# Attention with post-layernorm and an fp8-rounded dense layer: output normalised before it is turned, moved by DMA, and wider stack loads

## The chip, the cores and the metric

The kernel runs on one core of one Trainium2 chip. The metric is the device time of one execution in microseconds; three timed runs gave 2614.53, 2616.61 and 2621.35 us, median 2616.61. Engines are called PE (TensorE; PEld its weight loads), ACT (ScalarE), DVE (VectorE), POOL (GpSimd) and SP (SyncE, which here issues all DMAs).

## The reference

Sixteen sequences of 1024 tokens, 256 wide, go through one block:

```
qkv  = x @ (sigma_qkv / s(W_qkv) * W_qkv)           # s: one power iteration from u
q, k, v in 16 heads of 16
att  = softmax(where(causal, q k^T / 4, -big))
x    = layernorm(x + (att v) @ (sigma_proj / s(W_proj) * W_proj))
x_dq = float8_e4m3(clip(x / input_scale, -448, 448)) * input_scale
x    = layernorm(x + x_dq @ (weight_fp8 * weight_scale)^T + bias)
```

Layernorm has no weights and eps 1e-5. The rounding to fp8 makes the first layernorm's output sensitive, so q and k are kept to float32 accuracy as three bf16 parts each.

## The kernel before

**Batches and groups.** A batch is one sequence, a group is four heads (`HG`), so there are 64 groups. Queries are handled in two halves of 512 columns, c = 1 (the later tokens) first. A group has twelve steps (`STEPS`): eight key tiles for c = 1, four for c = 0. In a step PE makes transposed scores of four heads (L829), ACT takes their exponentials (L946), POOL masks the diagonal block (L1133), and two steps later PE multiplies by v (L848) into one PSUM bank: 32 rows per head, 16 of output and then rows of sums, since v is widened by ones.

**Exact scores.** q and k lie in DRAM (`scratch_qk`) as three bf16 parts, written by the projection. `load_stacks` (L581) brings them to SBUF in six blocks of 16 rows each, pairs of parts whose products count: 12 DMAs per group, into one of three stack buffers, two groups ahead. Row maxima are subtracted in the matmul itself: three more rows of the q stack hold the shift of each query and three of the k stack hold -1. While group u runs, the maxima of group u + 1 are made: "max" jobs on PE (L861) and DVE (L1025, L1030), POOL splits the maxima into three bf16 parts (L1150 to L1157), a "shift" job turns them on PE (L870), DVE copies them (L1045), and SP moves them, one DMA per head, into the q stack (L754). There is a shift job for each half; that for c = 1 is needed at the first scores of the next group.

**Output.** When a half's values are done, ACT evacuates the bank (L953, `a_out_t`). The "out" job has PE turn it in four fp32 transposes (L877) into a bank; DVE takes reciprocals of the sums (L1050) and multiplies (L1055, `a_out_n`); SP stores it to DRAM (L761, `scratch_out`).

**Projection and finish.** Beside the attention of a batch, the projection of the batch after next ("p_" events: q and k parts L886, L959, L1063, L963, L1161; v L891) and the finish of the batch before ("f_" events) are woven in. The finish of a half loads the stored output (L731, `f_o`), turns it in two jobs of four fp32 transposes (L898), copies it (L974, `f_ot`), projects it (L906), adds x (L1071), makes layernorm statistics (L1083, L1088, then POOL's L1166 to L1174), scales (L979), rounds to fp8 by DVE and POOL steps (L984, L1093, L1097, L1101, L1185, L1189), turns x_q (L914), multiplies (L924), adds (L1078), and normalises and stores (L996, L798).

**Order.** One list of events, the same for all engines, sets the order: each engine goes through it and does its part. `group_events` lays the scores, values and evacuations of a group, and puts jobs between the scores where the share of job costs spent meets the share of step costs spent; `attention_jobs` lists the jobs with their costs. `weave` puts the slots of projection and finish (one PE job each, with what follows it on the other engines) at the "gap" events, two a step. Max, shift and out jobs rotate over three PSUM banks, the woven jobs all use a fourth. SP goes through the same list, so a wait of one of its events holds all DMAs behind it; the same is true of POOL. At the beginning of each group ("begin") SP issues the loads of the group after next, when the scores of the group that used the buffer are done.

## Time and profile before

| | us |
|---|---|
| timed runs, median (lowest to highest) | 2616.61 (2614.53 to 2621.35) |
| the profiled execution's own time | 2609.78 |
| its span, first to last instruction | 2608.1 |

Mean granted TensorE clock over the span: 0.978 of full speed. DMA queue of the kernel: 257872 packets, 272.06 MB, 53.4% of the time of 16 engines. Busy times of an engine are the union of its instructions; matmul ends are modelled, so two matmuls that follow each other overlap in the record, and what a job costs PE is read from its start to the start of the next. A wait row gives who waited, for whom, the total, how many times and the longest. A busy engine that waits for another in most gaps is not the bound, whatever its share.

### The profile page before, as it was taken

The page shows a single profiled execution, that of the slowest core. Times are in us where ns is not written, and L with a number is a line of the kernel's source. Part 1 is how long each engine was busy: PE and PEld are TensorE (multiplying, and loading weights), DVE is VectorE, ACT ScalarE, POOL GpSimd, SP SyncE. Part 2 cuts the span into 40 slices and gives each one's busy share as a digit, 9 for nine tenths or more (in the row PEclk, how much of TensorE's full clock was granted, in tenths as well). Part 3 has the DMA queues.
Part 4 walks back from the last instruction along what each step waited for, and adds up shares of the span by engine and source line. Part 5 has one row for each costly group of instructions (what it writes and reads, how often), then busy time and mean ns, then how long its engine had stood idle before and what let it go on. Part 6 is the DMA issues. An engine that isn't in the chain of part 4 may idle for free.

```text
span 2608.1 us, 51150 instructions
## 1 busy us (share of the span) xinstructions
PE 2454.3 (94%) x16660; PEld 1207.0 (46%) x16660; DVE 2041.9 (78%) x6823; ACT 1855.4 (71%) x4292; POOL 983.9 (38%) x1810
## 2 busy tenths in 40 slices
PE   4499999999999999999999999999999999999994
PEld 3244444444444445444444444444444444443333
DVE  2477788788888888888888888888888888888753
ACT  3177777777777777777777777777777777777672
POOL 1122244443334434334443433444343344424243
PEclk8899999999999999999999999999999999999996
DMA  2656545645664664566466456546646654655301
GB/s 87 132 108 107 119 90 118 131 81 126 112 123 92 121 131 78 128 114 121 92 123 131 76 129 114 117 92 127 129 74 133 108 122 92 120 99 74 77 16 61
DMA packets 258137, 275.33 MB, mean 106 GB/s; under 512 B 87248, under 2 KB 187856, under 8 KB 257872
## 3 DMA queue, kind: packets, MB, share of 16 engines
q1 hardware_dynamic: 257872, 272.06, 53.4%
q8 instruction: 134, 2.20, 0.4%
q14 instruction: 131, 1.07, 0.2%
HBM read 169.74 MB, written 100.66 MB: 104 GB/s over the span
## 4 chain that ended last, share of the span: by engine, by line
PE 66%; DVE 14%; ACT 7%; POOL 5%; issue 3%; DMA 2%; SPq 0%; ACTq 0%; DVEq 0%; POOLq 0%
PE a_pv L848 16%; PE a_s L829 16%; PE a_bank L861 13%; PE a_bank L886 6%; DVE a_masked L1025 5%; PE a_bank L906 4%; PE a_bank L891 4%; ACT a_probs L946 3%; PE a_bank L924 3%; DVE p_left L1063 2%; DVE a_row_part L1030 2%; POOL f_xq L1189 2%; PE a_bank L877 2%; POOL f_scaled L1185 2%; PE a_bank L870 1%
## 5 line engine op out<-in xcount | busy, mean ns | idle before, releaser
L946 ACT ACTIVATE a_probs<-a_s 128x512 f32<-128x512 f32 (+3 forms) x3072 | 1404.7, 494 | 446.1 <-PE a_s L829 422.8
L1025 DVE CUSTOM_DVE_ANT_0 a_masked<-a_bank,w_causal 128x128 f32<-128x128 f32 (+3 forms) x2048 | 901.4, 485 | 159.5 <-PE a_bank L861 156.9
L829 PE MATMUL a_s<-a_q,a_k 99*128 99x512 bf16 (+3 forms) x3072 | 992.9, 331 | 21.7 <-ACT a_probs L946 19.1
L861 PE MATMUL a_bank<-a_k,a_q 96*128 96x512 bf16 (+3 forms) x3072 | 790.1, 327 | 33.8 <-DMA a_q<-scratch_qk 22.6
L1030 DVE TENSOR_REDUCE a_row_part<-a_bank 128x1 f32<-128x512 f32 x1024 | 667.8, 683 | 131.3 <-PE a_bank L861 127.0
L1133 POOL TENSOR_SCALAR_AFFINE_SELECT a_probs<-a_probs 128x512 f32<-128x512 f32 x512 | 325.1, 635 | 898.1 <-ACT a_probs L946 898.1
L848 PE MATMUL a_pv<-a_probs,a_v 128*32 128x512 f32 (+3 forms) x6144 | 656.7, 499 | 5.2 <-POOL a_probs L1133 5.2
L829 PEld LDWEIGHTS a_s<-a_q,a_k 99*128 99x128 bf16 x3072 | 289.5, 97 | 645.6 <-ACT a_probs L946 476.3
L861 PEld LDWEIGHTS a_bank<-a_k,a_q 96*128 96x128 bf16 x3072 | 289.4, 98 | 228.2 <-issue 25.2
L886 PE MATMUL a_bank<-p_xt,w_qk 128*128 128x256 f32 x1024 | 274.7, 393 | 30.9 <-DVE p_left L1063 20.0
L1161 POOL TENSOR_TENSOR p_parts<-p_left,p_parts 128x256 bf16<-128x256 f32 x256 | 174.5, 683 | 307.7 <-ACT p_parts L963 307.6
L848 PEld LDWEIGHTS a_pv<-a_probs,a_v 128*32 128x32 f32 x6144 | 121.1, 108 | 223.1 <-issue 156.7
L886 PEld LDWEIGHTS a_bank<-p_xt,w_qk 128*128 128x128 f32 x1024 | 187.2, 195 | 73.9 <-DVE p_left L1063 24.5
L1063 DVE TENSOR_TENSOR p_left<-a_bank,p_parts 128x256 f32<-128x256 f32 x256 | 108.1, 422 | 130.1 <-ACT p_parts L959 129.0
L963 ACT ACTIVATE p_parts<-p_left 128x256 bf16<-128x256 f32 x256 | 106.5, 416 | 83.3 <-DVE p_left L1063 81.1
L959 ACT ACTIVATE p_parts<-a_bank 128x256 bf16<-128x256 f32 x256 | 98.5, 385 | 93.7 <-PE a_bank L886 68.2
L906 PE MATMUL a_bank<-w_proj,f_ot 128*128 128x256 f32 x512 | 136.6, 392 | 6.0 <-ACT f_ot L974 6.0
L891 PE MATMUL a_bank<-w_v,p_xt 128*128 128x256 f32 x512 | 133.6, 384 | 1.4 <-DVE p_left L1063 1.3
L924 PE MATMUL a_bank<-w_ffn,f_xqt 128*128 128x256 bf16 x768 | 109.5, 282 | 2.7 <-ACT f_xqt L988 2.5
L906 PEld LDWEIGHTS a_bank<-w_proj,f_ot 128*128 128x128 f32 x512 | 97.3, 195 | 30.5 <-issue 6.5
L1083 DVE BATCH_NORM_STATS2 f_stats<-f_y 128x6 f32<-128x256 f32 x256 | 106.4, 418 | 0.0
L891 PEld LDWEIGHTS a_bank<-w_v,p_xt 128*128 128x128 f32 x512 | 91.7, 189 | 22.0 <-DVE p_left L1063 2.9
(92 smaller groups left out, 1877.6 us busy)
## 6 DMA issues: line engine op xcount, KB each, us to landing
scratch_qk<-p_parts SPq DMA_DIRECT2D x96, 512.0 KB, 5.9
a_k<-scratch_qk SPq DMA_DIRECT2D x384, 128.0 KB, 6.7
a_q<-scratch_qk SPq DMA_DIRECT2D x384, 128.0 KB, 7.2
p_xt<-batch_transposed SPq DMA_DIRECT2D x32, 512.0 KB, 5.1
scratch_v<-p_v SPq DMA_DIRECT2D x32, 512.0 KB, 3.4
a_vin<-scratch_v SPq DMA_DIRECT2D x64, 256.0 KB, 9.6
scratch_out<-a_out_n SPq DMA_DIRECT2D x128, 128.0 KB, 2.6
f_x<-L_attn_batch SPq DMA_DIRECT2D x32, 512.0 KB, 4.1
```

What stands on the lines that cost most here:

```text
L829: nc.tensor.matmul(s_ps[(HG * s + h) % S_BANKS][:, 0:cols], k_stack[buf][0:STACK, h, kt * P:(kt + 1) * P], q_stack[buf][0:STACK, h, first: ...
L848: last = nc.tensor.matmul(pv_ps[32 * h:32 * h + 32, at:at + cols], v_ones[u % 2][:, kt, h, :], probs[s % PROBS][:, h, 0:cols], start=kt == ...
L861: last = nc.tensor.matmul(into[:, i * n:(i + 1) * n], q_stack[buf][0:ROWS, h0 + i, qt * P:(qt + 1) * P], k_stack[buf][0:ROWS, h0 + i, k0:k ...
L886: last = nc.tensor.matmul(into[:, 0:COLS], W["qk"][:, c, g, :], p_x_t[h][:, c, cols], start=c == 0, stop=c == KC - 1)
L891: last = nc.tensor.matmul(into[:, 0:D], p_x_t[h][:, c, x * P:(x + 1) * P], W["v"][:, c, :], start=c == 0, stop=c == KC - 1)
L906: last = nc.tensor.matmul(into[:, 0:D], f_o_t[:, c, x * P:(x + 1) * P], W["proj"][:, c, :], start=c == 0, stop=c == KC - 1)
L924: last = nc.tensor.matmul(into[:, 0:D], x_qt[:, c, x * P:(x + 1) * P], W["ffn"][:, part, c, :], start=(c, part) == (0, 0), stop=(c, part) ...
L946: nc.scalar.activation(probs[s % PROBS][:, h, 0:cols], s_ps[(HG * s + h) % S_BANKS][:, 0:cols], ACT.Exp, scale=SCALE).then_inc(exp_done, 1)
L1025: last = nc.vector.tensor_tensor_reduce(out=masked[job.bank][:, i * cols:(i + 1) * cols], in0=from_bank[:, i * cols:(i + 1) * cols], in1=W ...
L1030: last = nc.vector.tensor_reduce(to, from_bank[:, 0:heads * cols].rearrange("p (h k) -> p h k", h=heads), AX.X, ALU.max)
L1133: nc.gpsimd.affine_select(out=block_, in_=block_, compare_op=ALU.is_ge, fill=0.0, base=0, pattern=[[0, HG], [1, P]], channel_multiplier=-1 ...
L1161: nc.gpsimd.tensor_tensor(part[:, 2], p_left[x % 2][:], part[:, 1], ALU.subtract).then_inc(p_lo_ready, 1)
```

## The change

The output is normalised while it is still turned (features in partitions), and goes to the finish by DMA from SBUF to SBUF, without transposes. For each half of a group, at fixed steps (`NORMALISE`): SP moves the four rows of sums, 4 x 512, into 128 x 16; DVE takes the reciprocal; SP stores it to DRAM and loads it again in four DMAs, each head's 512 values on 32 rows; POOL multiplies `a_out_t` by it in place; SP moves each head's 16 rows to their place in `f_ot`, which is now whole and double buffered. The "out" and "f_ot" jobs, their copies and loads are gone. ACT's evacuation now waits until the moves out of that buffer are done.

Stack loads are six per group: the rows of a stack are now ordered (feature, part), so that one DMA fills 48, 32 or 16 rows, with the four heads' 1024 columns contiguous in DRAM (the weights' columns are ordered feature, head for that). The shift moves are one per bf16 part instead of one per head. The slots of projection and finish are in another order, the steps of the finish chain lie in other slots, and the last steps of a batch's second half are carried into the next batch's first slots.

```
+NORMALISE = {9: [("sum_move", 0, 1)], 0: [("inverse", -1, 1)],
+             1: [("sum_move", -1, 0), ("inv_store", -1, 1)], 2: [("inv_load", -1, 1)],
+             3: [("inverse", -1, 0)], 4: [("normalise", -1, 1), ("inv_store", -1, 0)], 6: [("o_move", -1, 1), ("inv_load", -1, 0)],
+             8: [("normalise", -1, 0)], 10: [("o_move", -1, 0)]}
...
-    out.insert(MAXIMA_LATE + 3, Event("out", 0, 1, 0, 0.9, M_BANK))
-    out.insert(8, Event("out", -1, 0, 0, 0.9, M_BANK))
...
+        out += [Event(kind, u + du, c) for kind, du, c in NORMALISE.get(s, ()) if not (first and du < 0)]
...
-    slots = front0 + p0[:8] + front1[:2] + back0 + front1[2:] + p0[8:] + p1[:8] + back1 + p1[8:]
+    slots = front0 + p0 + back0 + front1 + p1 + back1
+    beside(slots, (carried, 0), (middle0, mid0_at), (after0, after0_at), (middle1, mid1_at))
...
+    row = 0
+    for part in range(3):
+        parts = 3 - part
+        rows = slice(row, row + parts * HD)
+        k_rows = S["qk"][b, g, 0:parts, GD:P, :].rearrange("t (d h) n -> d t (h n)", h=HG)
+        eng.dma_start(k_stack[rows, :, :], k_rows).then_inc(loaded, 16)
+        q_rows = S["qk"][b, g, part, 0:GD, :].rearrange("(d h) n -> d (h n)", h=HG)
+        eng.dma_start(q_stack[rows, :, :], q_rows.unsqueeze(1).to_broadcast([HD, parts, HG * N])
+                      ).then_inc(loaded, 16)
+        row += parts * HD
...
+                        for part in range(3):
+                            sp.dma_start(stack[ROWS + part:ROWS + part + 1, :, x * HALF:(x + 1) * HALF],
+                                         shift_t[x][part:3 * HG:3, :]).then_inc(shift_loaded[x], 16)
+                    if e.kind == "sum_move":
+                        sp.wait_ge(evacuated, 2 * group + 1 - x + 1)
+                        wait_past(sp, inv_ready, 2 * group - x)
+                        sp.dma_start(sums[x][:], out_t[x][HD:P:2 * HD, :]).then_inc(sums_moved[x], 16)
+                    if e.kind == "inv_store":
+                        sp.wait_ge(inv_ready, 2 * group + 1 - x + 1)
+                        sp.dma_start(S["inv"][group, x].rearrange("(p f) -> p f", p=P), inv_sum[x][:]
+                                     ).then_inc(inv_stored[x], 16)
+                    if e.kind == "inv_load":
+                        sp.wait_ge(inv_stored[x], 16 * (group + 1))
+                        wait_past(sp, normalised, 2 * group - x)
+                        for head in range(HG):
+                            sp.dma_start(inv_wide[x][2 * HD * head:2 * HD * head + 2 * HD, :],
+                                         S["inv"][group, x, head * HALF:(head + 1) * HALF].partition_broadcast(2 * HD)
+                                         ).then_inc(inv_loaded[x], 16)
+                    if e.kind == "o_move":
+                        sp.wait_ge(normalised, 2 * group + 1 - x + 1)
...
+                        for head in range(HG):
+                            row = g % 2 * GD + head * HD
+                            sp.dma_start(f_o_t[to_batch % 2][row:row + HD, g // 2, x * HALF:(x + 1) * HALF],
+                                         out_t[x][32 * head:32 * head + HD, :]).then_inc(o_moved[x], 16)
...
+                            pe.wait_ge(o_moved[1 - h], head_moves * NG * (b + 1))
...
-                            act.wait_ge(inv_ready, 2 * group + 1 - x)
+                        wait_past(act, o_moved[x], head_moves * group)
...
+                    if e.kind == "inverse":
+                        dve.wait_ge(sums_moved[x], 16 * (group + 1))
+                        wait_past(dve, inv_stored[x], 16 * group)
+                        nc.vector.reciprocal(inv_sum[x][:], sums[x][:]).then_inc(inv_ready, 1)
...
+                    if e.kind == "normalise":
+                        pool.wait_ge(inv_loaded[x], head_moves * (group + 1))
+                        nc.gpsimd.tensor_tensor(out_t[x][:], out_t[x][:], inv_wide[x][:], ALU.mult
+                                                ).then_inc(normalised, 1)
```

## Rows read from the trace of the kernel before

**Rows 1.** The page, part 1: busy us, share of the span, instructions.
```profile
PE 2454.3 (94%) x16660; PEld 1207.0 (46%) x16660; DVE 2041.9 (78%) x6823; ACT 1855.4 (71%) x4292; POOL 983.9 (38%) x1810
```

**Rows 2.** Stretches: length, busy us of PE, PEld, DVE, ACT, POOL, clock, DMA.
```profile
133.10:309.70 176.60, 174.29 (x1157) 78.58 (x1156) 136.79 (x453) 128.47 (x306) 50.63 (x105) 0.99 0.53 104
...
1034.90:1187.40 152.50, 150.42 (x1041) 74.30 (x1040) 126.79 (x425) 115.02 (x268) 61.27 (x113) 1.00 0.58 112
...
2396.20:2545.00 148.80, 134.28 (x932) 56.97 (x932) 101.54 (x349) 103.99 (x234) 55.60 (x99) 0.94 0.32 60
2545.00:2608.10 63.10, 28.08 (x128) 20.29 (x124) 18.20 (x63) 18.01 (x34) 23.48 (x33) 0.65 0.18 59
```

**Rows 3.** Waits, steady batch 1034.9 to 1187.4: total us, times, longest.
```profile
PEld a_s L829 <- ACT a_probs L946: 29.2, 47, 1.0
ACT a_probs L946 <- PE a_s L829: 24.7, 48, 1.8
...
PE a_s L829 <- ACT a_probs L946: 1.0, 3, 0.5
...
PE a_bank L914 <- POOL f_xq L1189: 0.3, 1, 0.3
```

**Rows 4.** Groups by line and form, whole span: busy us, mean ns, idle before.
```profile
L1185 POOL TENSOR_TENSOR f_scaled<-f_scaled,f_magic 128x512 f32<-128x512 f32 x64 | 84.1, 1314 | 44.6 <-DVE f_magic L1101 44.6
...
L877 PE MATMUL a_bank<-w_ident,a_out_t 128*128 128x128 f32 x512 | 78.5, 275 | 4.0 <-DVE a_row_part L1030 2.9 <-ACT a_out_t L953 1.1
...
L974 ACT ACTIVATE f_ot<-a_bank 128x512 f32<-128x512 f32 x64 | 40.5, 633 | 8.8 <-PE a_bank L898 8.8
L898 PE MATMUL a_bank<-w_ident,f_o 128*128 128x128 f32 x256 | 39.3, 277 | 0.0
...
L1093 DVE TENSOR_SCALAR f_scaled<-f_scaled 128x512 f32<-128x512 f32 x64 | 27.7, 467 | 7.5 <-ACT f_scaled L984 7.5
```

**Rows 5.** PE in order of time, end of a steady group: start, us, what.
```profile
1027.72 0.39 PE L870 MATMUL a_bank<-w_ident_b,a_shift 128*12 128x128 bf16 x4
1028.03 1.13 PE L886 MATMUL a_bank<-p_xt,w_qk 128*128 128x256 f32 x4
1029.00 0.27 PE L829 MATMUL a_s<-a_q,a_k 99*128 99x256 bf16 x1
1029.12 0.60 PE L877 MATMUL a_bank<-w_ident,a_out_t 128*128 128x128 f32 x4
1029.55 0.27 PE L829 MATMUL a_s<-a_q,a_k 99*128 99x256 bf16 x1
...
1034.92 0.38 PE L829 MATMUL a_s<-a_q,a_k 99*128 99x512 bf16 x1
```

**Rows 6.** Waits over the whole span, for a DMA: total us, times, longest.
```profile
PE a_bank L861 <- DMA a_q<-scratch_qk: 22.6, 1, 22.6
...
PEld a_s L829 <- DMA a_q<-a_shift_t: 0.4, 1, 0.4
```

**Rows 7.** SP's DMA issues in order of time, same group: start, us, what.
```profile
1029.70 2.74 SPq L754 DMA_DIRECT2D a_q<-a_shift_t  x4
...
1034.82 0.43 SPq L581 DMA_DIRECT2D a_k<-scratch_qk  x1
```

**Rows 8.** The page, part 6: DMA issues, KB each, median us to landing.
```profile
a_vin<-scratch_v SPq DMA_DIRECT2D x64, 256.0 KB, 9.6
scratch_out<-a_out_n SPq DMA_DIRECT2D x128, 128.0 KB, 2.6
...
f_o<-scratch_out SPq DMA_DIRECT2D x32, 512.0 KB, 6.0
```

**Rows 9.** Order of time in the tail, after the last scores.
```profile
2549.19 0.60 ACT L953 ACTIVATE a_out_t<-a_pv 128x512 f32<-128x512 f32 x1
...
2553.79 5.34 PE L906 MATMUL a_bank<-w_proj,f_ot 128*128 128x256 f32 x16 [0.78 <-ACT f_ot L974]
...
2565.19 6.45 PE L906 MATMUL a_bank<-w_proj,f_ot 128*128 128x256 f32 x16 [5.19 <-ACT f_ot L974]
```

**Rows 10.** PE in order of time, first maxima matmul of the run.
```profile
92.67 0.59 PE L861 MATMUL a_bank<-a_k,a_q 96*128 96x512 bf16 x1 [22.55 <-DMA a_q<-scratch_qk]
```

More of the change, by code:

```diff
@@ L339, in lay_jobs @@
         while todo and jobs_spent * steps_cost <= steps_spent * jobs_cost:
[L340 to L346 removed]
+            e = todo.pop(0)
             jobs_spent += e.cost
@@ L410, in project_items @@
         slots.append([pe, Event("p_v_copy", ahead, t, h, needs=pe)])
+    slots[-3].append(Event("p_store_qk", ahead, 0, h))
     slots[-1].append(Event("p_store_v", ahead, 0, h, needs=pe))
@@ L422, in finish_items @@
     front, back = [], []
-    for c in range(KC):
-        pe = Event("f_ot", ahead, c, h, 0.55, fills)
-        front.append([pe, ev("f_ot_copy", c, pe)])
-    ot_last = pe
-    front[-1].append(ev("f_load_o", 0, pe))
     adds = []
     for t in range(HT):
-        pe = Event("f_pj", ahead, t, h, 0.95, fills, needs=ot_last)
+        pe = Event("f_pj", ahead, t, h, 0.95, fills)
         front.append([pe, ev("f_add1", t, pe)])
@@ L576, in load_stacks @@
     buf = (NG * b + g) % STACKS
-    for r in range(len(Q_PARTS)):
-        rows = slice(r * HD, (r + 1) * HD)
-        for stack, part, first in ((T["k_stack"], K_PARTS[r], GD), (T["q_stack"], Q_PARTS[r], 0)):
-            src = S["qk"][bass.ds(b, 1), g, part, first:first + GD, :]
-            eng.dma_start(stack[buf][rows, :, :], src.rearrange("a (h d) n -> (a d) h n", h=HG)
-                          ).then_inc(T["stack_loaded"][buf], 16)
+    q_stack, k_stack, loaded = T["q_stack"][buf], T["k_stack"][buf], T["stack_loaded"][buf]
+    row = 0
[8 more added lines that the diff above has]
+        row += parts * HD
 def load_v(eng, S, T, b, g):
@@ L608, in layers_block @@
     slots, next_load = finish_script(-1, X_BANK)
+    slots[-3].append(next_load)
     last = weave([e for u in range(1, NG) for e in group_events(u, last=u == NG - 1)], slots)
-    last.insert(next(i for i, e in enumerate(last) if (e.kind, e.u, e.x) == ("out", NG - 1, 1)) + 1, next_load)
     last += [Event("values", NG - 1, s) for s in range(NS - LAG, NS)]
-    last += [Event("evacuate", NG - 1, 0), Event("out", NG - 1, 0, fills=M_BANK)]
+    last.append(Event("evacuate", NG - 1, 0))
+    last += [Event(kind, NG + du, c) for s in range(NS) for kind, du, c in NORMALISE.get(s, ()) if du < 0]
     segments += [(loops, last), (loops, weave([], finish_script(0, ALL_BANKS)[0]))]
@@ L641, in layers_block @@
         p_v = m.sb("p_v", [P, NG, HT, GD])
-        f_o = m.sb("f_o", [P, HT, D])
         f_x = m.sb("f_x", [P, HT, D])
-        f_o_t = m.sb("f_ot", [P, KC, HALF])
+        f_o_t = [m.sb(f"f_ot{i}", [P, KC, N]) for i in range(2)]
         y1 = m.sb("f_y1", [P, HT, D])
@@ L784, in handle @@
                         load_finish_x(b, 0)
-                        load_output(b, 0)
-                    if e.kind == "f_load_o" and h == 0:
-                        sp.wait_ge(full, made.number + 1)
-                        load_output(b, 1)
                     if e.kind == "f_load_x" and h == 0:
@@ L873, in handle @@
                         last.then_inc(full, 1)
-                    if e.kind == "out":
-                        pe.wait_ge(evacuated, 2 * group + 1 - x + 1)
-                        for t in range(HT):
-                            last = nc.tensor.transpose(into[:, t * P:(t + 1) * P], out_t[x][:, t * P:(t + 1) * P],
-                                                       W["ident"][:])
-                        last.then_inc(full, 1)
                     if e.kind == "p_qk":
@@ L893, in handle @@
                         last.then_inc(full, 1)
[L894 removed]
+                    if e.kind == "f_pj":
+                        b, at = it + u, (1 - h) * HALF + x * P
                         if x == 0:
[L896 to L904 removed]
+                            pe.wait_ge(o_moved[1 - h], head_moves * NG * (b + 1))
                         for c in range(KC):
[L906 removed]
+                            last = nc.tensor.matmul(into[:, 0:D], f_o_t[b % 2][:, c, at:at + P], W["proj"][:, c, :],
                                                     start=c == 0, stop=c == KC - 1)
@@ L971, in handle @@
                                              ACT.Copy).then_inc(free[made.bank], 1)
-                    if e.kind == "f_ot_copy":
-                        act.wait_ge(full, made.number + 1)
-                        nc.scalar.activation(f_o_t[:, x, :], bank[made.bank][:], ACT.Copy
-                                             ).then_inc(free[made.bank], 1)
                     if e.kind == "f_x1":
```

148 lines of the change are left out of this document (53 added, 95 removed).

## The prediction

> **What bounds the kernel now.** I read the busy shares first, then the stretches, then the waits inside one steady batch, and last the order of time on TensorE and on the DMA queue. TensorE (PE) is busy in 94% of the span, VectorE 78%, ScalarE 71%, GpSimd 38% [rows 1]. That average hides stages, so I cut the span by the batches of the attention loop (152.5 us each in the middle). In such a batch PE is busy 150.4 of 152.5 us, in the stretch before them 174.3 of 176.6; only the last batch (134.3 of 148.8) and the tail (28.1 of 63.1) leave it idle [rows 2]. A busy PE may still be paced by somebody else, so the waits of the steady batch decide: ScalarE (ACT) waits 24.7 us for scores of PE, while PE itself waits 1.0 us for ACT [rows 3]. The weight loads wait 29.2 us for ACT, but they lie under running matmuls. So in the steady part PE's own instruction stream is the time, and what leaves that stream is worth its full length.
>
> The Trainium skill (Perfetto Trace Analysis, Identifying the Most-Contended Engine) says that matmul busy time is a poor measure of distance to roofline and wants the weight-load share instead, which is 46% here. By that rule PE has headroom and could be paced by another engine; that is my second rival below. ACT's 24.7 us of waiting for PE speaks against it, without excluding it once PE is faster.
>
> **What goes from PE.** Per group of four heads, two jobs of four fp32 transposes (L877) turn the attention output: 16 x 4 x 2 = 128 jobs. Per half batch, two more jobs (L898) turn it back after its trip through DRAM: 64. A job holds PE for 0.43 us, from its start at 1029.12 to the next score matmul at 1029.55 [rows 5]; the L898 jobs have the same form and the same mean (277 against 275 ns [rows 4]), so I use 0.44 for all. 192 x 0.44 = 84.5 us. Five jobs lie in the tail, leaving 82.3. Of the 24 or so jobs in the finish-only and last batches half may fall into time that PE idles anyway (14.5 us idle in the last one [rows 2]): 24 x 0.44 / 2 = 5.3 off. **Term 1: -77 us**, bounds -72 and -84.5.
>
> With them go the ACT copies of f_ot, 64 x 0.633 = 40.5 us [rows 4], and VectorE's (DVE's) 128 products from PSUM; the reciprocals stay, now reading SBUF. Neither engine bounds, so this pays nothing directly, but it keeps ACT (115 of 152.5 us busy) and DVE (127) below the shorter batch of about 147 us.
>
> **What the finish chain gets.** Its stages are spread further apart (clip and mask earlier, pull a slot before the transposes of x_q). PE waits 0.3 us a steady batch on x_q [rows 3], 4 us over the 13 batches of that kind. **Term 2: -2 us**, bounds 0 and -4.
>
> **What is added, and where it hides.** Normalisation becomes a chain of hops per half group: row of sums to [128x16] (1 DMA), DVE reciprocal, store (1 DMA), four broadcast loads, one GpSimd (POOL) product 128x512, four moves into f_ot. POOL: the nearest row with that form takes 1.31 us [rows 4]; 128 x 1.31 = 168 us, on an engine 61% idle; a batch gets 10.5 us more beside 61. It stands behind the masking (L1133) of steps 4 and 8, and the next masking is a step (38.1 / 12 = 3.2 us) later, with values two steps behind scores. Cost 0 while its data is there. SP: before, a group issues 12 stack loads, 8 shift moves, 2 stores; after, 6 + 6 + 20 (2 + 2 + 8 + 8). An issue is 0.43 to 0.69 us [rows 7], so at most 32 x 0.69 = 22 of 38 us: SP does not fill. DVE's reciprocal waits for a move issued three steps (9.5 us) before for one half, two for the other; the landing rows run from 2.6 us (128 KB) to 9.6 us (the v load behind a group's stacks) [rows 8].
>
> The Trainium skill (SBUF - State Buffer, Who interferes with whom) says that GpSimd and a VectorE instruction in a 2-port mode lock each other out of a shared port for a whole instruction. By it each of the 128 new products could hold a DVE copy or scalar operation for up to its own 1.31 us, at most 168 us of DVE; only if all of it met a full DVE would it reach PE. The trace shows the clip (L1093) at 467 ns mean [rows 4], hardly varying although POOL works beside it, so the sum takes nothing for it.
>
> **The shift, which is on the path.** The row shifts of the next group must reach q_stack before its first scores. In the steady group shown, PE transposes them at 1027.72, SP issues four moves at 1029.70 for 2.74 us, and PE starts the next group's scores at 1034.92 [rows 5, 7]. The last issue starts at about 1031.8; with the 2.6 us of the nearest landing [rows 8] it is there at 1034.4, with 0.5 us to spare. PE waited for it once in the whole run, 0.4 us [rows 6]. Three things move. A job is laid at the first score slot whose share of the group's planned steps reaches the share of job costs laid before it. For the second shift that share is 0.840 with the out jobs (22.3 of 26.6) and 0.865 without (21.4 of 24.8), by the costs written in the code; the slots there are 0.844 (last of step 9) and 0.879 (first of step 10), so it falls one slot later. That puts a fill (1028.03 to 1029.00, 0.97 us) and a score matmul of 0.12 ahead of it where a fill stands there. One move fewer gives 0.69 back. And the next scores come 0.44 earlier, the out job that lay between being gone. 0.5 - 1.1 + 0.7 - 0.4 = -0.3 us in a group with a fill, and some 0.2 to spare without one. Slots fill 42 of 96 gaps of a batch, so about 28 of 63 groups: **term 3: +6 us** taken (8 by this sum; the 0.5 is a low end as the shift moves are tiny), bounds 0 and +63 (a whole microsecond in each).
>
> The new sum move of step 9 stands ahead of this shift on SP; it waits for the evacuation, which ACT has done before DVE's copy of the shift, so I cost it 0.
>
> **Start.** PE waits 22.6 us for the first stack [rows 6]; 12 loads are issued at 0.43 us each [rows 7] and move 16 rows each. Six issues save 2.6 us, and transfers of 48 rows with 8 KB runs should not be slower: **term 4: -4 us**, bounds 0 and -8.
>
> **Tail.** The last evacuation ends at 2549.79; projection of the first half starts at 2553.79 and of the second at 2565.19 [rows 9]. After: SP sits at the second half's sum move until that evacuation, then store (0.6 + 2.6), loads (3 x 0.43 + 4, between the 2.6 and 6.0 of [rows 8]), product 1.3, moves 1.3 + 2.6: 13.7, so 2563.5. The other half's loads are behind: +22.0, so 2571.8 against 2565.2. **Term 5: +7 us**, bounds 0 and +13.
>
> Sum: -77 - 2 - 4 + 6 + 7 = -70. The profiled execution took 2609.8 (span 2608.1 and 1.7 around it), so 2540; the median of the timed runs is 6.8 above it, so by the same difference **2547 us**, 2.7% faster.
>
> **Rivals.**
> *Shift late everywhere* (term 3 at its upper bound): the two ends above are 57 us apart, so 2604. For: the spare time is under a microsecond and the shift moves later. Against: PE waited once, and a move fewer is issued.
> *ACT or DVE paces once PE is lighter*: then the gain is ACT's own 40.5 us, with terms 4 and 5: 2616.6 - 40.5 - 4 + 7 = 2579. For: weight loads wait 29.2 us per batch on ACT. Against: ACT idles 37 of 152 us.
> *The larger loads are no quicker*: term 4 goes, 2551.
> *The chain of hops is late (slower).* Place: POOL, in order, at the product of step 4. SP can issue the inverse store after step 1; store landing + four issues (1.7) + load landing must fit three steps (9.5 us), and one step (3.2) more before values of PE are held by the masking queued behind it. With 2.6 and 6.0 it fits (10.3 against 12.7). The point is a landing sum of 10.6 us. With 9.6 (the v load, issued last behind a group's burst) and 6.0 it is 5.0 us over in each of 63 groups: +315, so 2862. Against: the burst is issued in half the time and the store comes behind its end.
>
> **Chances.** Forecast 0.60, own range 2525 to 2572 (terms at their ends, few together); loads no quicker 0.05; ACT paces 0.11; shift late 0.12, of which 0.07 faster, 0.04 within and 0.01 slower; hops late 0.12. A difference under 0.3% (8 us) can hardly be told from none. Faster 0.83, same 0.04, slower 0.13. The range 2524 to 2602 leaves out the hops and the worst of the late shifts.
>
> **What would show it.** L877 and L898 gone and a steady batch of about 147 us with PE still over 97% busy: term 1. PE or its weight load waiting for the shift moves 0.1 us per group: term 3; a microsecond each: the first rival. POOL waiting for the inverse loads, or ACT's evacuation for the moves: the slower rival. PE idle growing with waits on ACT: the second. First maxima matmul before 90 us instead of 92.7 [rows 10]: term 4. Time from last evacuation to the end growing by 7 from 58.3 us: term 5. A steady batch above 150 us would make the forecast wrong.

## The result: 1.1% faster, less than half of the forecast

The changed kernel takes 2587.77 us (median of 4 runs, 2584.68 to 2590.68) against 2616.46 (2614.53 to 2621.35): ratio 0.9893, interval 0.9876 to 0.9909. Timed a second time it came out at 0.9895. The gain is 29 us where 70 were forecast. The profiled execution has a span of 2583.0 us against 2608.1, so 25.1 us are there to be found in the traces.

The page of the kernel after, part 1 (answers [rows 1]), and the two lines on the DMA engines:

```profile
PE 2383.6 (92%) x15892; PEld 1122.0 (43%) x15892; DVE 1974.5 (76%) x6695; ACT 1817.4 (70%) x4228; POOL 1147.2 (44%) x1938
...
DMA packets 219225, 294.20 MB, mean 114 GB/s; under 512 B 64720, under 2 KB 165328, under 8 KB 206672
...
q1 hardware_dynamic: 218960, 290.98, 49.4%
```

768 matmul records fewer are the 192 jobs of four transposes. PE's busy time falls by 70.7 us, and its share from 94 to 92%: part of what was taken away came back as idle time. The stretches of the kernel after (length, busy us of PE, PEld, DVE, ACT, POOL, clock, DMA; answers [rows 2]):

```profile
130.20:311.20 181.00, 172.96 (x1121) 74.49 (x1120) 133.38 (x445) 126.85 (x307) 60.91 (x114) 0.98 0.51 110
1026.30:1176.00 149.70, 146.15 (x993) 69.07 (x992) 122.48 (x416) 112.86 (x265) 71.56 (x120) 1.00 0.53 122
2368.70:2516.70 148.00, 126.94 (x877) 50.87 (x877) 96.35 (x333) 102.99 (x234) 64.31 (x110) 0.97 0.30 71
2516.70:2583.00 66.30, 21.27 (x104) 15.54 (x104) 17.29 (x61) 13.51 (x25) 23.68 (x30) 0.63 0.14 44
```

A steady batch went from 152.5 to 149.7 us, not to 147. Cut at the first scores of the groups, the whole span adds up as follows (my cuts, the same group numbers in both traces):

| stretch | before | after | difference |
|---|---|---|---|
| start to the first scores | 133.1 | 130.2 | -2.9 |
| the first five groups | 176.6 | 181.0 | +4.4 |
| the batch behind them | 152.3 | 151.6 | -0.7 |
| 12 steady batches | 1830.8 | 1796.9 | -33.9 |
| from there to the end | 315.3 | 323.3 | +8.0 |

By the prediction's own durations (12 jobs of 0.44 us in a batch) the 12 batches should have given 63.4 us. They gave 33.9. PE's starts say where the rest is. The jobs taken out had occupied 5.67 us of a batch (eight of 0.49, four of 0.44, from start to start), more than forecast: 68.0 us in the 12 batches, so the other jobs take 34 us more than they did. PE's idle time there, as the trace has it, grew from 25.3 to 43.4 us. A second measure sees waits that the modelled ends hide. I compared the distance from each matmul's start to the next start with the usual distance for that pair. Usual is here the lowest tenth of what that pair shows in the kernels of this document, and an excess under 0.05 us is not counted. The excess, apart from that among the value matmuls (184.7 in both), rose from 53 to 82 us over the 12 batches: ahead of the maxima jobs (L874) from about 7 to 36, ahead of the scores (L842) from 24 to 38. If the usual distance is taken from the kernels before and after alone, 82 becomes 76 and 38 becomes 32; the size depends on the choice, the direction does not. PE's remaining jobs wait more than they did.

The waits in the steady batch of the kernel after hardly show it (answers [rows 3]; engine, line, what it waited for, total us, times, longest):

```profile
PEld a_s L842 <- ACT a_probs L946: 27.9, 48, 0.9
ACT a_probs L946 <- PE a_s L842: 24.1, 45, 0.9
...
DVE a_inv L1044 <- DMA a_sums<-a_out_t: 1.1, 1, 1.1
PE a_s L842 <- ACT a_probs L946: 0.9, 2, 0.4
PE a_bank L874 <- DVE a_row_part L1024: 0.9, 2, 0.4
```

The whole span shows waits that the kernel before did not have (answers [rows 6]; of the kernel before only `a_q<-a_shift_t` is there, with 0.4):

```profile
POOL a_out_t L1143 <- DMA a_inv_wide<-scratch_inv: 52.8, 42, 7.0
DVE a_inv L1044 <- DMA a_sums<-a_out_t: 39.0, 25, 9.7
...
PE a_bank L906 <- DMA f_ot<-a_out_t: 12.3, 2, 11.4
...
PE a_bank L874 <- DVE a_shift_t L1039: 6.5, 4, 2.6
...
PE a_s L842 <- DMA a_q<-a_shift_t: 0.6, 1, 0.6
```

The order of time in the first batch shows the first of two mechanisms (start, us, engine or SP's DMA queue, line, operation, what ended the idle time):

```profile
278.58 0.56 SPq L576 DMA_DIRECT2D a_q<-scratch_qk  x1
279.18 0.42 SPq L583 DMA_DIRECT2D a_vin<-scratch_v  x1
279.71 0.61 SPq L758 DMA_DIRECT2D a_sums<-a_out_t  x1
...
290.56 0.25 DVE L1044 RECIPROCAL a_inv<-a_sums 128x16 f32<-128x16 f32 x1 [4.59 <-DMA a_sums<-a_out_t]
290.73 0.35 DVE L1039 COPY a_shift_t<-a_bank 12x512 bf16<-12x512 bf16 x1
...
291.14 0.34 PE L874 MATMUL a_bank<-a_k,a_q 96*128 96x384 bf16 x1 [2.63 <-DVE a_shift_t L1039]
```

The move of the sums is issued right behind the seven loads of a group (275.31 to 279.18) and is there 10.8 us later, though it moves one small tile. DVE stands at the reciprocal for 4.59 us; the shift copy and the evacuations of PE's maxima banks are queued behind it, and PE idles 2.63 us. The chain of work that ended last has this as its longest piece (start, us, what; four of its five longest):

```profile
241.64 9.98 DMA a_sums<-a_out_t
279.71 10.83 DMA a_sums<-a_out_t
318.40 9.63 DMA a_sums<-a_out_t
543.80 9.48 DMA a_sums<-a_out_t
```

The Trainium skill (DMA: Bandwidth & Descriptors, Queues, rings and completion order) says that a DMA engine consumes the descriptors of one issuer's ring in order; all of these transfers are issued by SP, and the 10.8 us behind the burst against 1.9 us in the tail, where nothing is ahead of it (term 5 below), agree with it.

The second mechanism, in the steady batch:

```profile
1027.43 0.46 DVE L1079 TENSOR_SCALAR f_scaled<-f_scaled 128x512 f32<-128x512 f32 x1
1027.81 0.67 DVE L1024 TENSOR_REDUCE a_row_part<-a_bank 128x1 f32<-128x512 f32 x1
1028.41 0.42 DVE L1079 TENSOR_SCALAR f_scaled<-f_scaled 128x512 f32<-128x512 f32 x1
1028.50 0.85 POOL L1148 TENSOR_TENSOR p_parts<-p_left,p_parts 128x256 bf16<-128x256 f32 x1
1028.74 1.22 DVE L1083 TENSOR_SCALAR f_magic<-f_scaled 128x512 uint32<-128x512 uint32 x2
1029.89 1.28 DVE L1024 TENSOR_REDUCE a_row_part<-a_bank 128x1 f32<-128x512 f32 x2
1030.62 0.40 PE L874 MATMUL a_bank<-a_k,a_q 96*128 96x128 bf16 x4 [0.43 <-DVE a_row_part L1024]
```

The change put both clips (L1079) and both masks (L1083) of the finish chain into one slot, where the kernel before had them in two. DVE does 2.1 us of them around one evacuation of PE's banks, and PE, which has three banks for its maxima to run ahead in, comes to stand for 0.43 us.

### The profile page after: what moved, and what is told of

The parts are those of the page before. It is cut to its first block, busy times and chain, and to the rows that moved or that the text cites. A ratio compares the mean times of both kernels' runs of the same rounds, so it can differ in the third digit from the quotient of the medians.

```text
span 2583.0 us, 50342 instructions
## 1 busy us (share of the span) xinstructions
PE 2383.6 (92%) x15892; PEld 1122.0 (43%) x15892; DVE 1974.5 (76%) x6695; ACT 1817.4 (70%) x4228; POOL 1147.2 (44%) x1938
## 4 chain that ended last, share of the span: by engine, by line
PE 65%; DVE 10%; ACT 10%; DMA 5%; issue 5%; POOL 3%; SPq 2%; ACTq 0%; DVEq 0%; POOLq 0%
PE a_pv L861 17%; PE a_s L842 16%; PE a_bank L874 14%; PE a_bank L892 6%; ACT a_probs L946 4%; PE a_bank L897 4%; PE a_bank L906 4%; DMA a_sums<-a_out_t 3%; PE a_bank L924 3%; DVE p_left L1049 3%; DVE a_masked L1019 2%; DVE a_row_part L1024 2%; ACT p_parts L957 2%; ACT f_y L990 1%; PE a_bank L883 1%
## 5 line engine op out<-in xcount | busy, mean ns | idle before, releaser
L842 PE MATMUL a_s<-a_q,a_k 99*128 99x512 bf16 (+3 forms) x3072 | 985.1, 331 | 31.2 <-ACT a_probs L946 23.8
L874 PE MATMUL a_bank<-a_k,a_q 96*128 96x512 bf16 (+3 forms) x3072 | 828.0, 328 | 63.0 <-DMA a_q<-scratch_qk 21.1
L1024 DVE TENSOR_REDUCE a_row_part<-a_bank 128x1 f32<-128x512 f32 x1024 | 666.4, 681 | 133.7 <-PE a_bank L874 130.2
L842 PEld LDWEIGHTS a_s<-a_q,a_k 99*128 99x128 bf16 x3072 | 288.6, 97 | 671.0 <-ACT a_probs L946 472.1
L874 PEld LDWEIGHTS a_bank<-a_k,a_q 96*128 96x128 bf16 x3072 | 288.7, 98 | 293.7 <-DVE a_row_max L1019 37.2
L892 PEld LDWEIGHTS a_bank<-p_xt,w_qk 128*128 128x128 f32 x1024 | 192.8, 197 | 63.4 <-DVE p_left L1049 25.4
L1143 POOL TENSOR_TENSOR a_out_t<-a_out_t,a_inv_wide 128x512 f32<-128x512 f32 x128 | 163.9, 1280 | 53.5 <-DMA a_inv_wide<-scratch_inv 52.8
```

What stands on the lines that cost most here:

```text
L842: nc.tensor.matmul(s_ps[(HG * s + h) % S_BANKS][:, 0:cols], k_stack[buf][0:STACK, h, kt * P:(kt + 1) * P], q_stack[buf][0:STACK, h, first: ...
L874: last = nc.tensor.matmul(into[:, i * n:(i + 1) * n], q_stack[buf][0:ROWS, h0 + i, qt * P:(qt + 1) * P], k_stack[buf][0:ROWS, h0 + i, k0:k ...
L892: last = nc.tensor.matmul(into[:, 0:COLS], W["qk"][:, c, g, :], p_x_t[h][:, c, cols], start=c == 0, stop=c == KC - 1)
L1024: last = nc.vector.tensor_reduce(to, from_bank[:, 0:heads * cols].rearrange("p (h k) -> p h k", h=heads), AX.X, ALU.max)
```

## The experiments

All ratios are to the kernel before, run on the same chip. A batch is the mean of the 12 steady ones, from the first scores of group 9 to those of group 57, counted from 0.

| kernel | median us | ratio, interval | steady batch |
|---|---|---|---|
| before | 2616.46 | 1 | 152.6 |
| after | 2587.77 | 0.9893 (0.9876 to 0.9909) | 149.7 |
| before, one transpose of four | 2583.28 | 0.9869 (0.9849 to 0.9888) | 150.6 |
| after, dead transposes | 2635.01 | 1.0068 (1.0041 to 1.0095) | 153.3 |
| loads at step 2 | 2710.88 | 1.0351 (1.0326 to 1.0376) | 159.5 |
| clip and mask apart | 2569.50 | 0.9816 (0.9785 to 0.9848) | 148.4 |
| reciprocal later | 2569.08 | 0.9824 (0.9802 to 0.9846) | 149.0 |
| twelve loads | 2583.34 | 0.9869 (0.9846 to 0.9893) | 149.6 |
| shift a slot earlier | 2575.72 | 0.9855 (0.9833 to 0.9877) | 149.6 |
| spread out | 2547.35 | 0.9747 (0.9726 to 0.9767) | 147.5 |
| spread out, shift earlier | 2546.93 | 0.9732 (0.9701 to 0.9763) | 147.4 |
| narrow product | 2579.31 | 0.9854 (0.9827 to 0.9881) | 149.7 |
| before, clip and mask together | 2620.94 | 1.0022 (1.0008 to 1.0037) | 153.0 |
| after again | 2585.07 | 0.9895 (0.9879 to 0.9912) | 149.7 |

### What is PE's time worth? Transposes out of the kernel before, and back into the kernel after

```
 # kernel before, the out jobs (L877) and the f_ot jobs (L898)
-                        for t in range(HT):
+                        for t in range(1):
 # and ACT's copy of f_ot reads those 128 columns four times
```

> The kernel before with one fp32 transpose instead of four in every out job and every f_ot job (three quarters of the output is left out, every copy, product, DMA and wait stays). This takes only PE time away: 576 of 768 transposes, 0.11 us each from start to start, 63 us. Theory A (PE's own instruction stream is the time, and what leaves it is worth its length): 63 us less, 2.4% faster. Theory B (what PE gives back is partly taken by VectorE and ScalarE, whose bursts now reach PE as waits for banks and scores): about half of it, 30 to 40 us less, and PE's waits before max jobs grow.

```
 # kernel after, at the first maxima job of each half
+                        if x in (0, MAXIMA_LATE):
+                            for t in range(HT):
+                                nc.tensor.transpose(into[:, t * P:(t + 1) * P], W["ident"][:], W["ident"][:])
 # and ahead of the projection of each half, 2 * HT of them
```

> The changed kernel with the transposes put back as dead work on PE alone: four fp32 transposes of the identity ahead of two max jobs per group, eight ahead of each half's first projection job; 768 in all, into banks that the job behind overwrites. 192 times 0.44 us is 84 us of PE. Theory A: 84 us slower than the changed kernel (2672). Theory B: the dead work first fills waits that PE has anyway (2.4 us more per batch than before the change), so 45 to 60 us slower (2633 to 2648).

Three of four transposes out of 192 jobs are 63 us of PE; the time fell by 34 us (ratio 0.9869). The steady batch gave 2.0 of its 3.96 us (from 152.6 to 150.6), and PE's excess distances rose from 53 to 76 us. Dead transposes put 84 us of PE work into the kernel after; the time rose by 47 us (3.5 of 5.3 us in a steady batch), and the excess fell from 82 to 61. Over the whole run PE's time is worth some 55% both ways: the rest turns into, or is taken from, waits of PE's other jobs. In the first of these nothing else of the change was present, so this loss comes with taking the transposes out and needs no other edit. The two runs fit the reading that the transposes had been time in which DVE and ACT caught up; which of the two was behind at each place they do not show.

### The sums behind the group's loads

```
 # kernel after: the seven loads of group u + 2 are issued at step 2, behind the hops of one half
-             1: [("sum_move", -1, 0), ("inv_store", -1, 1)], 2: [("inv_load", -1, 1)],
+             1: [("sum_move", -1, 0), ("inv_store", -1, 1)], 2: [("inv_load", -1, 1), ("load", 0, 0)],
```

> The changed kernel with the six stack loads and the v load of a group issued at the end of step 2, behind the sum move, the inverse store and the inverse loads, instead of at the group's beginning. Theory C (the sum move of the half c = 0 queues behind the 1.8 MB burst, DVE's reciprocal waits in order for it, and the row maxima behind it are late): DVE's wait for the sum moves goes from 39 us to the 12 of the tail, the first batch regains some 5 us, the rest some 5 more: 8 to 12 us faster than the changed kernel. Rival (DVE's waits for it lie in slack): within 2 us of it.

DVE's wait for the sums fell from 39 to 12 us, as expected, but the kernel became 3.5% slower than the one before; both expectations missed that. Its waits over the whole span:

```profile
PEld a_s L840 <- DMA a_q<-a_shift_t: 90.4, 35, 4.3
PE a_s L840 <- DMA a_q<-a_shift_t: 78.8, 34, 3.9
...
POOL a_out_t L1141 <- DMA a_inv_wide<-scratch_inv: 32.4, 21, 7.1
```

The burst was not made shorter, only moved, and it now stood ahead of the row shift of the half c = 0 in step 4 (in one group the loads are issued from 1002.56 to 1006.60 us and the shift moves from 1008.36). The first scores of that half wait for it. So the run does not say what DVE's wait costs. It shows what another place in one queue can cost: 123 us more than the kernel after, 79 of them PE's waits for the shift moves. With these waits the granted clock of its steady batch at 1070.8 us was 0.96, where the others had 1.00. The opposite remedy leaves the burst and moves the one who waits:

```
 # kernel after
-             3: [("inverse", -1, 0)], 4: [("normalise", -1, 1), ("inv_store", -1, 0)],
-             6: [("o_move", -1, 1), ("inv_load", -1, 0)],
+             4: [("normalise", -1, 1)], 5: [("inverse", -1, 0)],
+             6: [("inv_store", -1, 0), ("o_move", -1, 1)], 7: [("inv_load", -1, 0)],
```

> The changed kernel with the second half's chain later: its reciprocal at step 5 instead of 3, its store at 6 instead of 4, its loads at 7 instead of 6. The burst of stack loads stays at the group's beginning. Theory C (the sum move queues behind the burst and DVE waits in order for it): the reciprocal now comes two steps, some 6 us, later than the move needs in the worst case seen (10.8 us to landing, waited 4.6), so DVE's wait falls from 39 us to the 12 of the tail and the first batch is 4 to 6 us shorter, 5 to 10 us in all. Rival (the moved loads make POOL's product of step 8 late): POOL's wait for the inverse loads grows from 53 us and nothing is gained.

Its whole-span waits:

```profile
POOL a_out_t L1143 <- DMA a_inv_wide<-scratch_inv: 103.8, 51, 7.0
...
DVE a_inv L1044 <- DMA a_sums<-a_out_t: 9.9, 2, 9.6
```

2569.08 us, ratio 0.9824, some 18 us better than the kernel after (by the two intervals at their ends, 8 to 28) and more than I expected. The span is 18.8 shorter: 4.5 in the first five groups, 3.7 in the next batch, 9.0 in the 12 steady ones, 1.9 behind them, less 0.4 at the start. The 9.0 are the firm part: in those batches DVE had waited 11.3 us for the sums, in 14 waits, and now never does. POOL waits twice as long, 103.8 us, and the kernel is faster all the same. The wait on DVE cost because PE's banks are queued behind it, as in the first batch above.

### The finish chain's stages

```
 # kernel after: clip of both column halves in one slot, mask in the next, as before
+    middle0, middle1 = (mid[:6] + [mid[6][:2], mid[6][2:]] + mid[7:] for mid in (middle0, middle1))
```

> The changed kernel with f_clip and f_and in two slots again, as before the change, instead of one (four DVE operations in a row, 2.1 us). Theory D: that burst costs PE the wait of 0.6 us before a max job in each half of a finish, 28 times, 16 us in all; apart they cost nothing: 12 to 16 us faster than the changed kernel. Rival (any order of the same DVE work meets full banks somewhere): within 4 us of it.

2569.50 us, ratio 0.9816, 18 to 20 us better than the kernel after. Of the span, 15.5 us are gained in the 12 steady batches, and PE's excess distances ahead of the maxima fell from 36 to about 20 us. DVE's mask by form, first in the kernel after, then in this one:

```profile
L1083 DVE TENSOR_SCALAR f_magic<-f_scaled 128x512 uint32<-128x512 uint32 x64 | 36.7, 610 | 0.0
```

```profile
L1084 DVE TENSOR_SCALAR f_magic<-f_scaled 128x512 uint32<-128x512 uint32 x64 | 24.4, 421 | 0.0
```

So the edit did two things: it broke up the burst, and it took 12 us off the masks, 26 of which had been twice as long (see the last section). The kernel before has 26 such masks too, so they are not what the change added, but this run does not separate what the shorter burst gave from what the shorter masks gave. It also moves the stages behind the mask one slot on.

The other way round, this one part of the change put into the kernel before:

```
 # kernel before
-        [ev("f_clip", 0), ev("f_clip", 1)],
-        [ev("f_and", 0), ev("f_and", 1)],
+        [ev("f_clip", 0), ev("f_clip", 1), ev("f_and", 0), ev("f_and", 1)],
+        [],
```

> The kernel before with one part of the change alone: clip and mask of both halves of the columns in one slot (four VectorE passes together), the slot behind them left empty, so that nothing else moves. Theory D (four passes of VectorE in one slot hold back the evacuation of TensorE's maxima whatever else runs; apart they gave the changed kernel 15.5 us in 12 steady batches): +8 to +18, ratio 1.003 to 1.007, TensorE's waits ahead of the maxima grow from 6.7 us in the steady batches by about as much. Rival (the transposes that lay between the maxima jobs in the kernel before gave VectorE the time to catch up, so the merger costs only where they are gone): within 4 us, ratio 0.999 to 1.002.

2620.94 against 2614.05 us, ratio 1.0022: +6 us, and +5.3 in the 12 batches (153.0 against 152.6 each). That lies between the two expectations. The same merger costs 18 us where the transposes are gone and 6 where they are there, so they may have covered a part of it. How large a part is open: in the kernel before the four passes stand at other places of the batch, and merged there none of the masks is a long one (26 of 64 are in the kernel before itself), so this run was given back the 12 us of DVE that the merged slot has to bear in the kernel after.

### What was expected to cost and did not

```
 # kernel after: the stack loads again by 16 rows of a part, six for k and six for q
+        for t in range(parts):
+            eng.dma_start(k_stack[row + t:row + parts * HD:parts, :, :], k_rows[:, t, :]).then_inc(loaded, 16)
```

> The changed kernel with twelve stack loads of 16 rows per group instead of six of 48, 32 and 16, same bytes, same 8 KB runs, same places in SBUF. If wide loads matter (the prediction's term 4 and the queue behind the burst): the first scores start 3 to 6 us later than 130.2, DVE's wait for the sum moves grows from 39 us, 5 to 20 us slower than the changed kernel. If it is the 8 KB run that shortens the burst: only the issue time, under 4 us slower.

```
 # kernel after
-    out.insert(MAXIMA_LATE + 6, Event("shift", 1, 1, 0, 0.3, M_BANK))
+    out.insert(MAXIMA_LATE + 5, Event("shift", 1, 1, 0, 0.3, M_BANK))
```

> The changed kernel with the second shift job one maximum earlier in the job list, so at the end of step 9 as before the change. The prediction's term 3 (a shift one slot late costs about 0.1 us a group, 6 us in all) says 4 to 8 us faster; the trace of the changed kernel, in which PE waits for the shift moves 0.6 us once, says no difference (within 2 us) or a little slower, as the job is then transposed before its split is done.

```
 # kernel after
-    nc.gpsimd.tensor_tensor(out_t[x][:], out_t[x][:], inv_wide[x][:], ALU.mult
+    nc.gpsimd.tensor_tensor(out_t[x][:, 0:16], out_t[x][:, 0:16], inv_wide[x][:, 0:16], ALU.mult
```

> The changed kernel with GpSimd's product of values and inverse cut from 512 to 16 columns (the outputs stay unnormalised in the other columns); all waits, loads, moves and their order stay. It takes some 1.1 of 1.28 us from each of 128 products, 140 us of GpSimd. Theory A (the product is hidden, as predicted): 2580 to 2590, steady batch at 149.7 us, VectorE's clip, mask and magic passes as long as before. Rival B (GpSimd and VectorE hold each other up, or the masking queued behind the product is late): at least 15 us less, 2565 to 2572, with shorter VectorE passes or fewer waits of TensorE on masked probabilities.

Twelve loads instead of six: 0.9869, not slower. The first maxima matmul came at 89.32 us (90.14 in the kernel after, 92.67 in [rows 10], and 92.1 and 92.0 in the two variants of the kernel before). Of the 2.5 us against the kernel before, 1.0 is there before the first load is issued (77.41 against 78.39; executions of one kernel differ by as much). From that issue to the first maxima matmul it is 14.3 us in the kernel before, 12.7 in the kernel after and 12.1 with twelve loads. So the loading itself is some 1.6 us quicker, and neither wider nor fewer loads are the cause. What is left is the other order of the data that is loaded; no run takes that by itself.

The shift a slot earlier: 0.9855. The 12 steady batches took 1795.7 against 1796.9 us, so there it is worth 1.2 us at most. What the profile shows as gained lies in the start (1.8) and the first five groups (5.2), and the twelve-loads kernel gained 3.4 in those same groups without touching the shift. The intervals of the two kernels overlap; I leave 0 to 10 us.

The product narrowed to 16 columns: POOL's 1280 ns became 225, 135 us less of its work, and the steady batches stayed at 149.7. The timed ratio, 0.9854, leaves up to 10 us outside them, and its interval touches that of the kernel after. The masks that take long were about as many (28 against 26). In the steady batches the product is hidden, as predicted.

### Together

The spread-out kernel takes clip and mask apart and the reciprocal later, puts the four result passes on ACT into single slots, and in the tail starts the first half's hops before the last values:

```
+    after0, after1 = (a[:3] + [a[3][:1], a[3][1:], a[4][:1], a[4][1:]] + a[5:] for a in (after0, after1))
...
+    last += [Event(kind, NG - 1, 1) for kind in ("inverse", "inv_store", "inv_load", "normalise")]
```

> The changed kernel with all that the waits point to: clip and mask in two slots, each f_result in a slot of its own (the pair holds ACT 1.2 us in step 5 of every second group, where PE waits 0.6 us for exponentials), the second half's reciprocal later as in e5, and in the last group the first half's chain of hops ahead of the last evacuation instead of behind it. 18 us as e4 measured, 24 x 0.6 = 14 for the results, 5 to 10 as e5, 5 to 9 in the tail: 40 to 50 us faster than the changed kernel, 2538 to 2548. If PE's waits only move to the next burst, 20 to 30 us.

2547.35 us (2545.89 to 2554.62), ratio 0.9747: 1.5% faster than the kernel after and 2.5% faster than the one before. Its steady batch:

```profile
1008.20:1155.60 147.40, 145.59 (x994) 69.32 (x993) 121.47 (x416) 112.61 (x265) 71.31 (x120) 1.00 0.55 124
```

PE idles 1.8 us of it (3.6 in the kernel after, 2.1 in the one before), and the excess distances of the 12 batches are back at 55 us, against 53 before and 82 after. The 38.9 us of span fall on the first five groups (6.1), the batch behind (4.0), the steady ones (27.2) and the groups behind those (2.2), less 0.6 at the start. Clip and mask apart (15.5) and the later reciprocal (9.0) make up 24.5 of the 27.2; the 2.7 left are what the single result passes can be worth. The tail edit gave nothing: from the last group's first scores to the end 101.5 against 101.3 us.

Against the kernel before, a steady batch of this kernel is 5.1 us shorter, where the transposes had occupied 5.67. So the 55% is no fixed price of PE's time: laid out like this, DVE's and ACT's work lets most of it through. The single result passes are new against the kernel before, so a small part of the 5.1 may be theirs.

> The spread-out kernel with the second row shift laid one score slot earlier, which is the whole of the term that I priced at +6 us. Theory A (the shift is not on the path in the steady batches: one slot earlier left the 12 steady batches at 1795.7 against 1796.9 us there, and what it gained lay in the first batch): 2539 to 2548, ratio to before 0.972 to 0.975, steady batches at 147.4 us as in the spread-out kernel. Theory B (the shift stands next on the path once other waits are gone): steady batches under 147.0 us each and 2530 to 2538.

2546.93, ratio 0.9732, steady batch 147.4: within what can be told, the same. The shift is not the next on the path.

> The changed kernel as it is, timed once more beside the kernel before, since the experiments on it gave gains of 4 to 18 us against a median taken at another time, and since its start (to the first scores) came out between 128 and 139 us in kernels that share it. If the comparisons by ratio hold: 0.987 to 0.991, steady batch at 149.7 us again. If this occasion favours kernels of this kind: under 0.987, and then the narrow product, the twelve loads and the earlier shift gained nothing, and the reciprocal and the clip gained less than read.

0.9895: the comparisons hold. What was read as 18 and 40 us stands; what was read as 2 to 10 is no more than what the first 130 us vary by (below), unless the steady batches show it.

## Why the prediction was wrong

The direction came out, the gain did not: 29 us for 70, and 2587.77 us lies above the forecast's own range of 2525 to 2572. Point by point.

**What bounds the kernel.** "What leaves that stream is worth its full length" is the step that failed. PE was busy in 150.4 of 152.5 us, and still its time was worth about 55%, shown by taking transposes out of the kernel before and by putting them into the kernel after. Some of the 34 us that came back in the 12 batches are counted as busy: 146.15 us of PE busy in the batch after, where 150.42 less the 5.67 taken out would be 144.75. The rest is idle time, 43.4 us for 25.3. I had argued from ACT's 24.7 us of waiting for PE [rows 3]. That wait excludes ACT as the bound on average; it says nothing of the microseconds in which DVE is late. The Trainium skill's rule (Perfetto Trace Analysis, Identifying the Most-Contended Engine), that matmul busy time is a poor measure of how close a kernel is to roofline, agrees with this trace: PE was busy in 94% of the span, and 63 us of its work were worth 34.

**Term 1, -77 us.** The work was sized right (5.67 us of a batch measured, 5.28 forecast), its worth not: the 12 steady batches gave 33.9 of 63.4 us, and another 24.5 came once two other edits were undone (clip and mask together, and the reciprocal of the second half at step 3). The steady batch predicted at about 147 us was 149.7 and is 147.5 in the spread-out kernel. The sentence that failed with it is that DVE and ACT stay "below the shorter batch": an average of 127 in 147 us hides bursts of 2 us.

**Term 2, -2 us.** Wrong in sign and size. I read the new list of stages as spread further apart and priced PE's wait for x_q; in the diff clip and mask of both halves had been put in one slot. Undone, it is worth 15.5 us in the 12 batches and 18 to 20 in all, the shorter masks included. Here the mistake was made while reading the diff, not the trace.

**What is added: DVE's reciprocal at 0.** I gave the sum move 2.6 to 9.6 us of landing and two to three steps of 3.2 us, wrote down both, and then summed nothing, though 9.6 does not fit into two steps. Behind the burst it took 9.5 to 10.8 us in the four rows above. Undone, this is worth about 18 us, 9.0 of them in the steady batches. The POOL product at 0 was right (steady batch 149.7 with 16 columns as with 512).

**Term 3, +6 us.** PE waited 0.6 us in the whole run for the shift moves, and a slot earlier left the steady batches within 1.2 us. Nearer to its lower bound of 0.

**Term 4, -4 us.** The first maxima matmul came 2.5 us earlier, at 90.14, just above the 90 that was asked for, and 1.0 us of that lies before the first load. The cause given (half the issues, wider transfers) is wrong, as twelve loads came at 89.32.

**Term 5, +7 us.** From the last evacuation to the end (answers [rows 9]):

```profile
2517.41 0.60 ACT L951 ACTIVATE a_out_t<-a_pv 128x512 f32<-128x512 f32 x1 [1.57 <-PE a_pv L861]
2518.04 0.60 SPq L758 DMA_DIRECT2D a_sums<-a_out_t  x1
...
2519.92 0.25 DVE L1044 RECIPROCAL a_inv<-a_sums 128x16 f32<-128x16 f32 x1 [9.67 <-DMA a_sums<-a_out_t]
...
2528.77 6.47 PE L906 MATMUL a_bank<-w_proj,f_ot 128*128 128x256 f32 x16 [11.41 <-DMA f_ot<-a_out_t]
...
2536.14 3.69 PE L906 MATMUL a_bank<-w_proj,f_ot 128*128 128x256 f32 x16 [0.90 <-DMA f_ot<-a_out_t]
```

2518.01 to 2583.0 is 65.0 us against 58.3: +6.7. The projections start 10.8 and 18.1 us behind the evacuation (13.7 and 22.0 forecast, 4.0 and 15.4 before): with no burst ahead, a sum is at DVE 1.9 us after its issue. So the 7 came out for another reason than the one given. I took the delay of the second projection for the delay of the end; it starts only 2.7 us later than before, and the other 4.0 lie behind it (46.9 us from there to the end, for 42.9). What takes them is open.

**The rivals.** *ACT or DVE paces* (2579) was nearest in time and in kind, but it named ACT's average, and what paces are bursts of DVE. *The chain of hops is late* happened at another place: on DVE at the reciprocal instead of on POOL at the product, at 18 us instead of 315; POOL's 52.8 us of waiting became 103.8 in a faster kernel, so they hold little up. Its point was also miscounted: 12.7 less the 1.7 of issues leaves 11.0 us for the landings and not 10.6, so 4.6 us over in each group and 290 in all. *Shift late* did not happen, *loads no quicker* half.

The edits of the spread-out kernel are worth 40 us together, and 45 us lie between the forecast for the profiled execution (2540) and its 2584.7. The spread-out kernel's profiled execution took 2545.9. The low worth of PE's time and the price of the two bad places are therefore not two sums to be added: together they would be more than what was missing, so they are in good part the same microseconds, seen from PE and from DVE. That the bad places are not all of it is shown by the kernel before with one transpose of four, which has neither and gave half.

## What to carry to other kernels

Before a busy engine's time is taken at its full length, ask which of its jobs give the engines behind it time to catch up, and take one such job out alone: here 63 us of PE work were worth 34. When instructions are moved in a hand-laid order, price each slot by its largest burst on an engine that frees somebody's banks, not by the batch's average. Count what is ahead of a small transfer in its issuer's queue: here the same move was there 1.9 us after its issue when alone and 9.5 to 10.8 us after it behind seven loads. Let the engine that waits for it do so with nothing urgent behind it, and look at who else is in that queue before moving the burst.

## What the runs showed of the hardware

**A DVE pass is longer beside POOL.** The mask of 128x512 takes 0.42 us alone and about 0.88 when it starts under a POOL product of p_parts (0.85 us in the kernel after, 0.67 in the one before), as the pair of 1.22 us above, started at 1028.74 under the POOL row of 1028.50. It was so in 26 of 64 masks in the kernels before and after, and in none of the kernel with clip and mask apart or of the kernel before with the two together. In the prediction I took the clip's mean of 467 ns [rows 4] for nearly constant; 13 of those 64 started under the same product and took 0.62. The Trainium skill (SBUF — State Buffer, Who interferes with whom) says that POOL and a DVE instruction in a 2-port mode lock each other out. The trace agrees, with some 0.45 us each for the masks, 12 us of DVE in all. The new product has next to no part in it: of 562 DVE instructions that started under it in the kernel after, two took longer than usual, by 0.8 us together, where the prediction's upper estimate was 168.

**The first 130 us vary with PE's clock.** First the narrow-product kernel, then the kernel after, which share all instructions up to there (85 to 110 and 110 to 128 us; the eighth column is the granted clock):

```profile
85.00:110.00 25.00, 16.13 (x39) 8.64 (x39) 10.28 (x31) 3.59 (x9) 3.29 (x5) 0.50 0.60 104
110.00:128.00 18.00, 16.37 (x46) 9.11 (x46) 11.13 (x39) 3.76 (x10) 3.55 (x8) 0.57 0.23 78
```

```profile
85.00:110.00 25.00, 13.85 (x49) 8.12 (x50) 12.98 (x38) 4.80 (x12) 4.04 (x7) 0.75 0.61 103
110.00:128.00 18.00, 11.97 (x57) 6.80 (x55) 12.87 (x49) 3.52 (x9) 2.80 (x7) 1.00 0.42 130
```

PE had waited 21 us for the first stack in both. In one execution it then ran on at 1.2 GHz (0.50) until 110 us and beyond, in the other it was back at 2.4 GHz earlier: the first scores came at 138.6 against 130.2 us. In the fourteen profiles they lie between 128.3 and 142.3, and in all five above 135 the clock of 85 to 110 us was 0.50 (0.74 to 0.83 in the other nine). So differences of under some 8 us between two profiles, the distance of the two above, have to be read in the steady batches. What decides which of the two happens, these runs don't show.
